# A two-block network on eight cores: a new order of stages, banks from a table, and six gelu buffers in place of four

**Profile.** The page is one execution under the profiler, slowest core; times in us unless marked ns, Lnnn a source line. Parts: engine busy times, 40 slices in busy tenths (PEclk is TensorE's granted clock), DMA queues, the critical chain, the costliest instruction groups (busy, mean ns, idle before and its releaser), DMA issues.

```text
span 233.6 us, 3838 instructions; the slowest of 8 cores (231.7 to 233.6 us)
## 1 busy us (share of the span) xinstructions
PE 210.3 (90%) x1272; PEld 98.4 (42%) x1272; DVE 146.0 (62%) x352; ACT 128.1 (55%) x187; POOL 117.0 (50%) x95
## 2 busy tenths in 40 slices
PE   6976889999999788899999999999999899999780
PEld 3853633335323223343344344343447533544370
DVE  2794989864555995336567454547558514757675
ACT  2572588855626962557646535568434464754160
POOL 6550022166887176564848796748725961000042
PEclk9999999889999999999999999999999999999976
DMA  6930000365894001899923630000000000000025
GB/s 155 284 114 4 0 0 1 86 158 119 171 255 98 0 0 34 190 220 237 231 59 79 159 81 0 0 3 1 0 3 3 0 0 0 0 3 0 1 76 203
DMA packets 10548, 17.67 MB, mean 76 GB/s; under 512 B 1200, under 2 KB 10272, under 8 KB 10528
## 3 DMA queue, kind: packets, MB, share of 16 engines
q1 hardware_dynamic: 10384, 17.29, 30.3%
q10 hardware_dynamic: 144, 0.13, 0.2%
HBM read 15.61 MB, written 1.81 MB: 75 GB/s over the span
## 4 chain that ended last, share of the span: by engine, by line
PE 62%; DVE 16%; issue 5%; DMA 5%; POOL 5%; ACT 4%; SPq 0%; DVEq 0%; ACTq 0%; POOLq 0%
PE up L955 22%; PE bank_O L964 17%; PE bank_T L878 5%; PE bank_O L1034 5%; PE bank_N L886 4%; PE bank_O L981 3%; POOL rstd L702 3%; DMA weight_bcast<-cw_scratch 2%; DVE norm_tok L1132 2%; DVE var_sum L1114 2%; DVE x L1165 2%; DMA const_early<-early 2%; PE bank_N L1009 1%; POOL x L711 1%; ACT L732 1%
## 5 line engine op out<-in xcount | busy, mean ns | idle before, releaser
L711 POOL TENSOR_TENSOR x<-x,weighted 128x448 f32<-128x448 f32 x56 | 63.7, 1138 | 36.1 <-DVE weighted L1236 31.9
L822 ACT ACTIVATE gelu<-up,w_first 128x896 f32<-128x896 f32 x56 | 54.6, 1003 | 40.0 <-PE up L955 23.8
L702 POOL TENSOR_TENSOR rstd<-var_sum,minus_half 112x8 f32<-112x8 f32 x23 | 37.6, 1641 | 37.2 <-DVE var_sum L1114 37.0
L955 PE MATMUL up<-norm,w_first 64*128 64x448 f32 x224 | 54.0, 584 | 2.4 <-ACT gelu L822 1.8
L964 PE MATMUL bank_O<-gelu,w_more 128*64 128x448 f32 x224 | 50.6, 555 | 2.3 <-DVE weighted L1236 0.9
L1236 DVE SCALAR_TENSOR_TENSOR weighted<-bank_O,w_first,weight_bcast 128x448 f32<-128x448 f32 x56 | 37.7, 682 | 23.0 <-PE bank_O L964 19.6
L1114 DVE TENSOR_REDUCE var_sum<-square 112x8 f32<-112x520 f32 x28 | 19.2, 693 | 20.1 <-ACT square L746 19.8
L955 PEld LDWEIGHTS up<-norm,w_first 64*128 64x128 f32 x224 | 18.8, 188 | 26.4 <-issue 24.1
L964 PEld LDWEIGHTS bank_O<-gelu,w_more 128*64 128x64 f32 x224 | 12.8, 135 | 32.6 <-issue 32.1
L722 POOL TENSOR_TENSOR x<-x,x_in 128x448 f32<-128x448 f32 x3 | 4.0, 1344 | 33.1 <-DVE x_in L1322 33.1
L878 PE MATMUL bank_T<-const_early,x 128*112 128x128 f32 x120 | 16.8, 283 | 1.8 <-DVE x L1165 1.1
(11 more groups left out here) (168 smaller groups left out, 230.6 us busy)
## 6 DMA issues: line engine op xcount, KB each, us to landing
weight_bcast<-cw_scratch SPq DMA_DIRECT2D x54, 224.0 KB, 6.4
x_in<-x SPq DMA_DIRECT2D x7, 224.0 KB, 5.8
out<-x SPq DMA_DIRECT2D x7, 224.0 KB, 2.2
w_more<-more SPq DMA_DIRECT2D x1, 626.5 KB, 10.0
w_first<-weights SPq DMA_DIRECT2D x1, 596.0 KB, 9.0
const_late<-late SPq DMA_DIRECT2D x1, 228.5 KB, 7.4
const_early<-early ACTq DMA_DIRECT2D x1, 128.0 KB, 4.1
cw_scratch<-cw_rows SPq DMA_DIRECT2D x1, 112.0 KB, 2.2
```

The costliest lines, as they stand in the source:

```text
L702: pool.tensor_tensor(RS[:, layer - 1, k, :], VS[:, layer - 1, k, :], HALF_NEG[0:TL, :], ALU.pow).then_inc(s_rs, 1)
L711: pool.tensor_tensor(chunk(X2, k), chunk(X2 if e else X1, k), TMP[:, slot(TMP_RING, "mulw", k, e), :], ALU.add).then_inc(s_acc, 1)
L822: act.activation(G[:, n % G_RING, :, :], Z[BANK[stage]][:, :, 0:T], func, bias=bias[:, e:e + 1]).then_inc(s_free[BANK[stage]], 1)
L955: last = pe.matmul(Z[BANK[stage]][:, i, 0:T], w[h, e, :], src[h, k * T:(k + 1) * T], start=True, stop=True)
```

**Old kernel.**

- median of 3 runs: 235.96 us (235.41 to 236.63)
- the profiled execution: 235.36 us
- its span, slowest core: 233.6 us (cores from 231.7 to 233.6)
- TensorE busy: 210.3 us, 90% of the span
- VectorE busy: 146.0 us, 62%
- ScalarE busy: 128.1 us, 55%
- GpSimd busy: 117.0 us, 50%
- the chain that ended last: PE 62%, DVE 16%, issue 5%, DMA 5%, POOL 5%, ACT 4%

**Computes.**

```python
def _L0_ffn_ref(x, gate_w, gate_b, W1, b1, W2, b2):
    logits = xf @ gate_w + gate_b
    probs = jax.nn.softmax(logits, axis=-1)
    top2_vals, top2_idx = jax.lax.top_k(probs, 2)
    cw = jnp.zeros((N, Ee), dtype=xf.dtype).at[jnp.arange(N)[:, None], top2_idx].add(top2_vals)

    def step(acc, params):
        w1, bb1, w2, bb2, we = params
        h = jax.nn.gelu(xf @ w1 + bb1, approximate=False)
        y = h @ w2 + bb2
        return (acc + we[:, None] * y, None)
...
def _L1_ffn_ref(x, attention_mask, wr, br, w1, b1, w2, b2):
    weights = (jnp.einsum('bsd,do->bso', x, wr) + br)[..., 0]
    k = max(1, int(CAPACITY * s))
    kk = k - 1 if k > 1 else 1
    _, idx = jax.lax.top_k(weights, k)
    sel_idx = idx[:, :kk]
...
x = x + _L0_conv_ref(_ln_c(x), L0_conv_W)
t = _to_tokens(x)
t = t + _L0_ffn_ref(_ln_t(t), L0_ffn_gate_w, L0_ffn_gate_b, L0_ffn_W1, L0_ffn_b1, L0_ffn_W2, L0_ffn_b2)
x = _from_tokens(t, x)
x = x + _L1_conv_ref(_ln_c(x), L1_conv_w1, L1_conv_b1, L1_conv_w2, L1_conv_b2, L1_conv_w3, L1_conv_b3, L1_conv_w4, L1_conv_b4)
t = _to_tokens(x)
t = t + _L1_ffn_ref(_ln_t(t), L1_ffn_attention_mask, L1_ffn_wr, L1_ffn_br, L1_ffn_w1, L1_ffn_b1, L1_ffn_w2, L1_ffn_b2)
```

**Modification.** The ring of gelu results has six buffers in place of four. The order is another one (nearly every number of `TIMETABLE` differs; three parts are shown). A stage's bank is read from a table, `HOMES`, in place of a round robin, and each stage that shares a pair of banks waits for the partner's uses by its own count. `fdown` is two stages, one for each half of the hidden units. The routing weights lie as four full segments of 784 columns in place of seven chunks in slots of 896, and are computed in two parts of 448 and 336 columns.

```diff
-SEGS, SLOTS = 4, 2
-assert SEGS * SLOTS >= CHUNKS
+SEGS = 4
+SEG = PIX // SEGS
+PARTS = (slice(0, T), slice(T, SEG))
+assert SEG % TL == 0
...
-SQ_RING, NT_RING, G_RING, TMP_RING = 2, 3, 4, 3
+SQ_RING, NT_RING, G_RING, TMP_RING = 2, 3, 6, 3
...
     "conv": {
-        (0,): 115.97, (1,): 137.18, (2,): 168.57, (3,): 164.56, (4,): 171.7, (5,): 178.35, (6,): 176.88,
+        (0,): 150.07, (1,): 140.48, (2,): 153.85, (3,): 156.39, (4,): 157.75, (5,): 166.56, (6,): 164.55,
     },
...
     "gate": {
-        (0,): 37.82, (1,): 48.71, (2,): 84.79,
+        (0,): 40.82, (1,): 49.05, (2,): 70.72,
     },
...
     "up": {
...
-        (0, 7): 48.01, (1, 0): 53.22, (1, 1): 54.17, (1, 2): 55.65, (1, 3): 59.09, (1, 4): 62.74, (1, 5): 63.69,
-        (1, 6): 69.14, (1, 7): 70.09, (2, 0): 73.44, (2, 1): 74.39, (2, 2): 75.87, (2, 3): 76.82, (2, 4): 79.57,
...
+        (0, 7): 42.88, (1, 0): 44.8, (1, 1): 49.48, (1, 2): 57.87, (1, 3): 59.72, (1, 4): 60.58, (1, 5): 61.97,
+        (1, 6): 62.83, (1, 7): 64.68, (2, 0): 65.54, (2, 1): 69.16, (2, 2): 70.02, (2, 3): 71.87, (2, 4): 72.73,
...
 def banks():
 
-    bank, turn, uses, last = {}, {}, Counter(), {b: -1 for b in BANKS}
-    z, o = 0, 0
-    for at, s in enumerate(ORDER):
-        name = s[0]
-        if name in Z_USERS or s in Z_TILES:
-            b, z = f"Z{z % 2}", z + 1
-        elif name in O_USERS or s in O_TILES:
-            b, o = f"O{o % 2}", o + 1
...
+    home = homes()
+    bank, turn, partner, uses, pairs = {}, {}, {}, Counter(), Counter()
+    for s in ORDER:
+        if s not in home:
             continue
+        b = home[s]
+        if s[0] == "fdown" and s[2]:
+            bank[s], turn[s] = b, turn["fdown", s[1], 0]
+            continue
+        bank[s], turn[s] = b, uses[b]
+        if s[0] in PAIR_USERS:
+            partner[s] = (b + "b", uses[b + "b"])
+            pairs[b] = uses[b] + 1
+        elif b[-1] == "b":
+            partner[s] = (b[:2], pairs[b[:2]])
+        if s[0] != "idle":
+            uses[b] += 1
+    return bank, turn, partner
...
                     if n >= G_RING:
                         old = line("gelu", "fgelu")[n - G_RING]
-                        full(act, *(("down", *old[1:]) if old[0] == "gelu" else ("fdown", old[1])))
+                        full(act, *(("down", *old[1:]) if old[0] == "gelu" else ("fdown", old[1], F_HALVES - 1)))
...
             def turn(*stage):
 
-                b = BANK[stage]
-                need(pe, s_free[b], TURN[stage])
-                if stage[0] == "up" and TURN[stage] == first_up[b]:
-                    pe.wait_ge(s_free[b + "b"], sum(BANK[s] == b + "b" for s in BANK))
+                need(pe, s_free[BANK[stage]], TURN[stage])
+                if stage in PARTNER:
+                    other, uses = PARTNER[stage]
+                    need(pe, s_free[other], uses)
...
                 elif name == "fdown":
-                    k, = piece
-                    turn(*stage)
-                    for h in range(F_HALVES):
-                        done(pe, "fup", k, h)
-                        for i in range(2):
-                            last = pe.matmul(flat(*stage)[C * i:C * i + C, 0:T], FW2[:, h, :], G[:, HIDDEN["fgelu", k, h] % G_RING, i, :],
-                                             start=h == 0, stop=h == F_HALVES - 1)
-                    last.then_inc(s_full[BANK[stage]], 1)
+                    k, h = piece
+                    if h == 0:
+                        turn(*stage)
+                    done(pe, "fup", k, h)
+                    for i in range(2):
+                        last = pe.matmul(flat(*stage)[C * i:C * i + C, 0:T], FW2[:, h, :], G[:, HIDDEN["fgelu", k, h] % G_RING, i, :],
+                                         start=h == 0, stop=h == F_HALVES - 1)
+                    if h == F_HALVES - 1:
+                        last.then_inc(s_full[BANK[stage]], 1)
...
-                    dve.tensor_scalar(HIT[:, :, :].rearrange("p s t -> p (s t)"), WR[:, :, :].rearrange("p s t -> p (s t)"),
+                    dve.tensor_scalar(HIT[:, :], WR[:, :],
                                       BASE[:, 3:4].bitcast(F32), None, ALU.is_ge, ALU.add, accum_out=CNT[:, :]).then_inc(s_cnt, 1)
```

More of the change, by code:

```diff
@@ L120 @@
     "acc": {
[8 rows of a table removed]
[8 rows of a table added]
     },
     "back": {
[4 rows of a table removed]
[4 rows of a table added]
     },
     "border": {
-        (): 217.7,
+        (): 201.73,
     },
     "cast": {
[4 rows of a table removed]
[4 rows of a table added]
     },
     "circ_pow": {
-        (): 21.56,
+        (): 20.9,
     },
     "circ_s": {
-        (): 22.21,
+        (): 21.55,
     },
     "circ_sum": {
-        (): 19.27,
+        (): 18.61,
     },
     "circ_vec": {
-        (): 20.68,
+        (): 20.02,
     },
     "circ_vec_read": {
-        (): 21.11,
+        (): 20.45,
     },
     "circ_z": {
-        (): 19.72,
+        (): 19.06,
@@ L162 @@
     },
     "circ_z_read": {
-        (): 20.07,
+        (): 19.41,
     },
     "columns": {
-        (0,): 213.32, (1,): 200.04,
+        (0,): 181.3, (1,): 183.26,
     },
     "columns_read": {
-        (0,): 214.43, (1,): 202.1,
+        (0,): 182.52, (1,): 185.84,
     },
     "conv": {
-        (0,): 115.97, (1,): 137.18, (2,): 168.57, (3,): 164.56, (4,): 171.7, (5,): 178.35, (6,): 176.88,
+        (0,): 150.07, (1,): 140.48, (2,): 153.85, (3,): 156.39, (4,): 157.75, (5,): 166.56, (6,): 164.55,
@@ L174 @@
     },
     "conv_read": {
-        (0,): 117.59, (1,): 138.8, (2,): 170.19, (3,): 166.18, (4,): 173.32, (5,): 179.97, (6,): 178.5,
+        (0,): 151.58, (1,): 143.09, (2,): 156.41, (3,): 158.23, (4,): 159.26, (5,): 168.07, (6,): 166.33,
     },
     "cw_read": {
-        (0,): 41.56, (1,): 50.94, (2,): 86.72,
+        (0,): 42.68, (1,): 50.99, (2,): 74.24,
     },
     "cw_rows": {
-        (0,): 38.74, (1,): 49.86, (2,): 86.07,
+        (0,): 41.52, (1,): 50.34, (2,): 73.59,
     },
     "decide": {
-        (0,): 196.98, (1,): 200.09, (2,): 203.09, (3,): 206.2, (4,): 209.31, (5,): 212.42, (6,): 214.78, (7,): 217.04,
+        (0,): 183.31, (1,): 186.81, (2,): 189.13, (3,): 191.49, (4,): 193.84, (5,): 196.19, (6,): 198.54, (7,): 200.89,
@@ L224 @@
     },
     "gate_centre": {
-        (): 12.98,
+        (): 11.32,
     },
     "gate_centre_read": {
-        (): 13.63,
+        (): 11.76,
     },
     "gate_exp": {
-        (0,): 31.68, (1,): 39.81, (2,): 76.41,
+        (0,): 31.39, (1,): 44.04, (2,): 64.85,
     },
     "gate_first": {
-        (0,): 32.24, (1,): 40.3, (2,): 76.29,
+        (0,): 34.81, (1,): 42.53, (2,): 62.86,
     },
     "gate_max": {
-        (0,): 30.93, (1,): 38.53, (2,): 74.65,
+        (0,): 30.64, (1,): 41.33, (2,): 61.22,
@@ L239 @@
     },
     "gate_scale": {
-        (0,): 30.45, (1,): 30.69, (2,): 33.18, (3,): 38.29, (4,): 74.37, (5,): 73.29, (6,): 73.53,
+        (0,): 29.79, (1,): 39.59, (2,): 38.65, (3,): 34.58, (4,): 44.69, (5,): 52.47, (6,): 60.37,
     },
     "gate_second": {
-        (0,): 33.42, (1,): 44.05, (2,): 78.46,
+        (0,): 37.95, (1,): 44.93, (2,): 65.59,
     },
     "gate_sum": {
-        (0,): 36.04, (1,): 47.57, (2,): 84.06,
+        (0,): 39.83, (1,): 47.89, (2,): 69.44,
     },
     "gelu": {
[8 rows of a table removed]
[8 rows of a table added]
@@ L258 @@
     },
     "gelu_table": {
-        (0,): 33.83, (1,): 42.01, (2,): 80.55,
+        (0,): 33.54, (1,): 46.3, (2,): 68.56,
     },
     "glog": {
-        (0,): 26.39, (1,): 34.16,
+        (0,): 25.13, (1,): 28.42,
     },
     "glog_read": {
-        (0,): 29.27, (1,): 72.11,
+        (0,): 27.72, (1,): 35.04,
     },
     "glog_rows": {
-        (0,): 27.51, (1,): 35.33,
+        (0,): 26.25, (1,): 29.54,
     },
     "glog_turn": {
-        (0,): 28.42, (1,): 71.04,
+        (0,): 26.97, (1,): 33.74,
@@ L289 @@
     },
     "mask_count": {
-        (): 219.01,
+        (): 203.63,
     },
     "mask_hits": {
-        (): 218.06,
+        (): 202.08,
     },
     "mask_rest": {
-        (): 219.47,
+        (): 204.08,
     },
     "mask_ties": {
-        (): 219.0,
+        (): 203.02,
     },
     "mask_wide": {
-        (0,): 221.53, (1,): 222.81, (2,): 222.18, (3,): 220.9, (4,): 224.74, (5,): 224.09, (6,): 223.46,
+        (0,): 207.94, (1,): 206.66, (2,): 207.3, (3,): 208.58, (4,): 206.02, (5,): 210.14, (6,): 205.38,
@@ L329 @@
     },
     "out_mul": {
-        (0,): 222.97, (1,): 224.84, (2,): 224.22, (3,): 222.34, (4,): 226.74, (5,): 227.98, (6,): 226.12,
+        (0,): 209.94, (1,): 208.7, (2,): 209.32, (3,): 210.56, (4,): 207.46, (5,): 212.42, (6,): 206.82,
     },
     "out_spread": {
-        (0,): 222.22, (1,): 223.5, (2,): 222.87, (3,): 221.59, (4,): 225.5, (5,): 226.1, (6,): 224.9,
+        (0,): 208.63, (1,): 207.35, (2,): 207.99, (3,): 209.27, (4,): 206.71, (5,): 211.32, (6,): 206.07,
     },
     "prep_conv": {
-        (): 36.42,
+        (): 31.95,
@@ L356 @@
     },
     "split": {
```

(171 more changed lines are left out.)

42 lines of the change are left out of this document (21 added, 21 removed), and 147 rows, old and new, of the table TIMETABLE.

**Estimate beforehand.** TensorE was taken to bound the kernel from 55 to 200 us; grouping 3, gaps 4, clock 1, routing 3 and the rest 2 summed to 13 us, so 235.96 becomes about 223 us, 8 times in 10 between 218 and 229.

**After the run.** Faster: a run takes 4.9% less time than it did.

The changed kernel takes 224.0 us (median of 4 runs, 223.31 to 226.08), beside 235.78 us (235.41 to 236.63) for the kernel before in the same session: a ratio of 0.951, 95% interval 0.9441 to 0.958. The profiled execution's span went from 233.6 to 221.8 us. In the later sessions the kernel before itself had medians from 237.4 to 238.5 us, so experiments are compared by their ratios to it, and by their traces. The ratios are of fast executions alone: a few of the kernel before took up to 263 us, at a lower granted clock.

A forecast was written before the change was run, and what follows sets the result against it.

The forecast's parts named there:

- Grouping: Expert stage on TensorE: putting lone up and down matmul pairs together saves about 0.1 us per up, 3 us in all.
- The gaps around the late gate: Third gate group moved ahead of most second-chunk experts: closes 3.5 us of TensorE gaps and 1 us behind 95 us, 4 us.
- The clock: TensorE's clock fall at 44.67 us, where one up pair takes 1.67 us, may go or come back: 1 us.
- Routing: Digit search: splitting the second FFN matmul and moving pieces ahead of and behind the search gives 3 of 6.5 us.
- Counting, an earlier start and a busier end: Narrower counting, an earlier start of layer one and a busier end of the kernel: 2 us together.
- The way to end slower: Three early gate chains and late convolutions starve TensorE, its clock halves, 15 us lost, near 238 us; chance of slower 0.05.

**Why the prediction was right in its time and wrong in a part of its sum.**

The time, 223 us forecast and 224.0 us measured, and the main reason held: TensorE bounds the kernel almost from end to end, its work stayed the same, and the kernel got faster because the places where it had nothing to do were filled. TensorE's time without matmuls fell from 23.3 to 16.8 us and its stand-in matmuls from 9.2 to 6.7 us. The main cause is the new order together with the stock that six gelu buffers allow. Parts of it were shown by undoing them one at a time in the changed kernel. Putting only the gate of the third group of chunks back to its late place cost 5 us by the ratios (230.17 us, 0.9726 of the kernel before in place of 0.951). Putting only the five FFN pieces that run behind the digit search back into it cost 3.7 us by the ratios, 4.7 us of span (228.89 us, ratio 0.9668). Letting the new order use only four gelu buffers in the expert stage cost 8 to 10 us (233.96 us, ratio 0.9861). The three overlap and need not add up, but the first two are most of the 11.8 us. The table of banks, the halved down matmul of the FFN and the narrower routing weights were not tried alone.

The steps one by one:

- **Grouping saves 3 us: wrong.** The step read the price of a change of kind rightly, 0.95 us for an up pair alone against 1.70 us for two, and the lone pairs of the old order too, 20 ups and 12 downs in the expert stage, but never counted those of the new order. There, 16 ups and 13 downs stand alone, worth 0.4 us at most by the step's own price, and TensorE's order has 184 runs of like stages against 177. Breaking six runs of two ups and two downs in the changed kernel into lone pairs cost about 1.7 us, near the 2.1 us worked out from that price, though the interval overlaps that of the changed kernel; this change just didn't save it. An order can be counted before it runs. The Trainium skill, "TensorEngine Tiling (Array Packing)", section Tiling Modes, says that changing the tiling mode, not just the tile, drains TensorE. The trace agrees: a second up pair behind its like adds 0.75 us, one behind another kind 0.95 us.
- **The gaps around the late gate are worth 4 us: right in size, incomplete in cause.** Between 80 and 100 us TensorE's gap went from 3.1 to 0.1 us, and with the gate late again the kernel lost 5 us. But the forecast had the gate's place as the whole reason, and full gelu buffers as what holds TensorE up meanwhile. They were not: with six buffers alone in the old order its waits for a gelu, 1.8 us, and for the gate's rows, 1.6 us, stayed the same to the tenth, and the longest wait for a gelu came from the gate's exponential on ScalarE, with a table load of 1.28 us before and behind it. Nor is the gate's place enough. With the gate alone made early, in the old order with four buffers, the kernel was 1.6% slower: VectorE worked on the gate's steps, TensorE waited 4.8 us for weighted products and its clock fell. Six buffers alone in the old order gave a ratio of 1.004, nothing. The new order held to four gelu buffers in the expert stage, with the ups kept in twos, came out at 0.986, with the losses at 44 to 55 us and at 79 to 85 us. So the early gate paid in the new order with its stock of gelu results, and not in the old one. Adding six buffers and earlier ups to the early gate in the old order was still 2.2% slower, so these parts don't suffice, and what else the order needs stays open.
- **The clock is worth 1 us: right, a little small.** The stretch from 44.67 us in which one up pair took 1.67 us lost about 1.7 us up to 49.5 us (granted clock 0.65), and is gone; it was in the slowest core alone, so in that execution it was worth at most the 1.0 us by which this core's span exceeds the next (233.6 against 232.6 us); gone too are the slow output transposes, 0.75 us apart, now 0.52 us.
- **Routing is worth 3 us: right in direction, too small.** The step took six digit periods for long ones, 6.5 us in all over the shortest; four were 3.28 us, and all seven together lay 5.2 us over it. The search shrank from 20.7 to 18.4 us, 2.2 us of it. Its periods went mostly to 2.53 us, not to the 2.20 us of the shortest before, since an up pair and half a down piece still fill each. The larger part lies behind the search: the mask stage takes some 5 us whether TensorE works or not, and with the pieces run there put back into the search the kernel took 3.7 us more by the ratios, 4.7 us of span. The step halved the gain "since the moved matmuls take time elsewhere"; moved into a hole of that length they took hardly any, as the first output transpose came 5.42 us behind the last count in place of 5.05 us.
- **Counting, an earlier start and a busier end give 2 us: half wrong.** Narrower counting took VectorE from 1.146 to 1.029 us for each of eight counts, 0.9 us in all, but that the kernel gained it is not shown: TensorE had no gap between 180 and 200 us (20.00 of 20 us busy), and VectorE waited 0.6 us for it in each of the digits between 195 and 203 us. The earlier start, taken as that of the expert stage, did not come: the first expert matmul runs 0.6 to 1.9 us later, core by core. The busier end came, with the pieces in the mask stage.
- **The way to end slower** had three early gates and late convolutions starve TensorE until its clock falls. In the changed kernel it didn't happen. It did when the early gate alone was put into the old order, its convolutions unmoved, and there it looked as described: a down pair took 1.57 us in place of 0.97 us, two took 3.25 us in place of 1.72 us.

So the sum of 13 us came near 11.8 us partly by luck: grouping, which gave next to nothing, and the earlier start were offset by the work in the mask stage.

**What to carry to other kernels.**

When one engine bounds the kernel, list the stretches in which it waits or runs stand-ins, and ask for each which chain of the other engines makes it; then bring work of its own that is ready at that time, and the buffers to hold it. Moving the chain alone only moves the wait: the same early gate was worth 5 us in the new order and cost 1.6% in the old one, and 2.2% there with six buffers and earlier ups. A wait for a result says which engine was late and not that a buffer was full: here six buffers alone left the two longest waits as they were. Count what an order is said to do, here the changes of kind, before giving it a price.

**What the runs showed of the hardware that was not expected.**

Short waits cost more than themselves. With the third gate alone made early in the old order, TensorE had 4.8 us of waits between 65 and 80 us, broken by matmuls; the granted clock fell from 2.4 GHz (1.00 from 66 to 72 us) to 1.2 GHz (0.50 from 76.5 to 79 us), and two down pairs took 3.25 us in place of 1.72 us. With the FFN pieces taken out from behind the search, some 3.3 us of waits were followed by seven rounds of output transposes, each 0.75 us behind the last in place of 0.52 us. Not every wait does it: those of 1.38 and 1.63 us in the kernel before, at 79 and 87 us, passed at a granted clock of 1.00. The Trainium skill, "TensorE: Matmul & The Clock Gate", Part 1, says that the lower clock is the default and that activity releases it. The trace agrees: the falls come right behind the waits, and in the first of these two runs the clock is back at 1.00 from 82 us, after matmuls almost without a gap from 75.4 us on. FFN matmuls that were needed anyway kept the clock up where seven stand-ins had not: behind the search of the changed kernel all eight cores stayed at 0.99 or 1.00 (210 to 217 us), with the stand-ins before the change three of the eight fell (0.63 to 0.67 from 222 to 227 us), and with the FFN pieces taken out, and one stand-in left, all eight did (0.50 to 0.73 from 215 to 221 us).
